# A graph attention kernel on one core: Sign counts, a shorter constants program, tables inside ranking, one block for ranking and attention, spread blank rows, column flags in merge, the output bias by TensorE

## The chip, the core and the metric

The kernel runs on one core of a Trainium2 chip. A core has TensorE (PE, matmuls; PEld is its weight load), VectorE (DVE), ScalarE (ACT), GpSimd (POOL) and SyncE (SP), each with an instruction queue of its own; they work beside each other and wait for each other through semaphores. SP, ACT and POOL issue DMAs, which 16 DMA engines carry out. The metric is the device time of one execution in microseconds, lower is better.

## What is computed

One graph attention layer with a residual and a layer norm over N = 6250 nodes of 128 features and E = 106250 edges, eight heads of 16. The reference, cut to what matters:

```python
q = (x @ q_w.T + q_b).reshape(n, HEADS, HEAD_DIM)   # k and v alike
row, col = edge_index                                # src, dst
scores = jnp.einsum('ehd,ehd->eh', q[row], k[col]) / jnp.sqrt(jnp.float32(HEAD_DIM))
scores = scores + edge_emb @ eb_w.T + eb_b
seg_max = jax.ops.segment_max(scores, row, num_segments=n)
exp_scores = jnp.exp(scores - seg_max[row])
seg_sum = jax.ops.segment_sum(exp_scores, row, num_segments=n)
attn = exp_scores / (seg_sum[row] + 1e-10)
out = jax.ops.segment_sum(attn[..., None] * v[col], row, num_segments=n)
out = out.reshape(n, HIDDEN) @ out_w.T + out_b
x = layernorm(x + out)
```

The edges come sorted by dst and are summed by src, so the kernel sorts them by src first.

## The kernel before

The nodes lie in B = 50 buckets of 127. Edges come in 104 ranking steps (SI) of 8 tiles (G) of 128; sorted, they fill T = 880 tiles, 110 attention steps of 8, every bucket beginning a new tile; what is left over are blank records. Eight programs run in order, each a block that ends with a drain and a barrier over all engines:

- **constants** (L118 to 250): loads src, dst and the weights on SP's queue; DVE splits src into its bucket `hi` and its place `lo` (L214 to 228, on 128 x 832); ACT clears `acc` (L195) and copies src and dst into `meta`; DVE copies the turned weights (to L250).
- **constants2** (L253 to 283): output weights permuted and turned, bias rows spread by PE.
- **prepare** (L320 to 445): counts edges per node and bucket. A step makes one-hots of `lo` (128 x 1024) and of `hi` and multiplies them on PE (L389), 8 matmuls that add up in `cnt_ps`. Rounds of R = 8 steps: DVE makes `hot_lo` in five (L439), ACT in three, `theirs`, by eight Squares (L409) and a Relu over the whole (L417). DVE makes every `hot_hi` (L440). POOL writes blank records and zeros by DMA.
- **tables** (L448 to 516): from the counts, each bucket's first tile and each node's first slot (`start_a`, `start_r`), and `bucket_of` for every tile, as chained DVE instructions between PE matmuls.
- **rank** (L540 to 957): for each step SP loads lo rows and edges; ACT makes one-hots of `lo` both ways (`lo_hots`, L800 to 811) and keeps the turned edges (L819); PE turns edges (L699), counts (L713 to 728), makes edge biases (L743) and slots (L755 to 760); DVE makes row numbers from the slots (L886 to 909); POOL scatters the 8 tiles of records into `sorted_records` (L682). It also projects q, k and v of the nodes. POOL works some steps late: ahead of a step's fifth scatter it waits for `slots_ready`, s + 3.
- **attend** (L968 to 1393): per step SP loads records, POOL gathers k and v rows of the 8 tiles (L1078), PE picks q (L1107), DVE multiplies (L1294) and makes scores and running maxima, ACT exponentiates, PE sums per node (L1139), DVE adds to `acc` (L1285). Sums of a bucket's open ends leave as pieces.
- **merge** (L1393 to 1582): joins pieces of nodes that cross tiles. Flags are rows of [8 x 880] on DVE (L1534 to 1563), between two scans (L1543, L1544); PE turns them into columns (L1493); pieces are scaled, turned, scanned, turned back and scattered by POOL (L1470). POOL adds the two halves of `acc` (L1462) and the output bias to `x_rows` (L1467).
- **finish** (L1585 to 1785): ten steps of five buckets: shares, output projection (L1673), residual, layer norm, store.

The loops run over four (ranking) or two steps per iteration; their first and last steps are written out. Each engine's order is the program's.

Of the kernel before, what the change touches and what calls it, by code (L numbers as in the profile page):

```python
# [23 lines left out]
P = 128  # L24
F32, BF16, I32 = mybir.dt.float32, mybir.dt.bfloat16, mybir.dt.int32
ALU = mybir.AluOpType
# [37 lines left out]
def build(nc, x, src, dst, edge, q_w, q_b, k_w, k_b, v_w, v_b, out_w, out_b, eb_w, eb_b, out):  # L64
# [7 lines left out]
    with ExitStack() as keep:  # L72
# [17 lines left out]
        with ExitStack() as queries:  # L90
            q3 = queries.enter_context(nc.sbuf_tensor("q3", [P, B, 3, D], BF16))
            with ExitStack() as ranks:
                rsb = lambda name, shape, dt: ranks.enter_context(nc.sbuf_tensor(name, shape, dt))
                r = {
                    "meta": rsb("meta", [P, CI, 3], I32),
                    "lo": rsb("lo", [P, CI], BF16), "hi": rsb("hi", [P, CI], BF16),
                    "neg_lo": rsb("neg_lo", [P, CI], F32),
                    "start_a": rsb("start_a", [P, BC], BF16), "start_r": rsb("start_r", [P, BC], BF16),
                }
                constants(nc, c, r, acc, src, dst, q_w, q_b, k_w, k_b, v_w, v_b, out_w, out_b, eb_w, eb_b)  # L100
                cnt = rsb("cnt", [P, BC], F32)
                prepare(nc, c, r, cnt, rec_dram, merge_dram, lo_dram)
                tables(nc, c, r, cnt)
                rank(nc, c, r, q3, edge, x, kv_dram, rec_dram, lo_dram)
            attend(nc, c, q3, acc, kv_dram, rec_dram, piece_dram, ends_dram)
# [12 lines left out]
def constants(nc, c, r, acc, src, dst, q_w, q_b, k_w, k_b, v_w, v_b, out_w, out_b, eb_w, eb_b):  # L118

    with ExitStack() as ctx:  # L120
# [5 lines left out]
        hii = sb("hii", [P, CI], I32)  # L126
        off = sb("off", [P, CI], F32)
        low = sb("low", [P, CI], F32)
        w_raw = sb("w_raw", [P, 5, D], F32)
        b_raw = sb("b_raw", [1, 3 * D + H], F32)  # L130
        w_ps = psum("w_ps", [P, 8, P], F32)
        w_in = sem("w_in")
        idx_in, blank_src, rest_in, split = map(sem, ("idx_in", "blank_src", "rest_in", "split"))
        filled = sem("filled")
        const_done = sem("const_done")
        w_turned = sem("w_turned")
        block = ctx.enter_context(nc.Block())
        @block.sync
        def _(sp):
            sp.dma_start(src_c[:, 0:EC], src[0:EC * P].rearrange("(p j) -> p j", p=P)).then_inc(idx_in, 16)  # L140
            sp.dma_start(dst_c[:, 0:EC], dst[0:EC * P].rearrange("(p j) -> p j", p=P)).then_inc(idx_in, 16)
            sp.wait_ge(blank_src, 2)
            sp.dma_start(src_c[0:REST, EC:EC + 1], src[EC * P:E].rearrange("(p j) -> p j", j=1)).then_inc(rest_in, 16)
            sp.dma_start(dst_c[0:REST, EC:EC + 1], dst[EC * P:E].rearrange("(p j) -> p j", j=1)).then_inc(rest_in, 16)
            for k, w in enumerate((k_w, v_w, q_w, out_w)):
                sp.dma_start(w_raw[:, k, :], w).then_inc(w_in, 16)
            sp.dma_start(w_raw[0:H, 4, :], eb_w).then_inc(w_in, 16)

            sp.dma_start(b_raw[0:1, 0:D], k_b.rearrange("(a n) -> a n", a=1)).then_inc(w_in, 16)
            sp.dma_start(b_raw[0:1, D:2 * D], v_b.rearrange("(a n) -> a n", a=1)).then_inc(w_in, 16)  # L150
            sp.dma_start(b_raw[0:1, 2 * D:3 * D], q_b.rearrange("(a n) -> a n", a=1)).then_inc(w_in, 16)
            sp.dma_start(c["b_out"][:], out_b.rearrange("(a n) -> a n", a=1)).then_inc(w_in, 16)
            sp.dma_start(b_raw[0:1, 3 * D:], eb_b.rearrange("(a n) -> a n", a=1)).then_inc(w_in, 16)
            sp.wait_ge(w_in, 16 * 10)

        @block.gpsimd
        def _(pool):
# [23 lines left out]
                               base=H - G * H, pattern=[[-1, G * H]], channel_multiplier=1).then_inc(const_done, 1)  # L181

        @block.tensor
        def _(pe):
            pe.wait_ge(w_in, 16 * 10)
            pe.wait_ge(const_done, 7)
            for k in range(4):
                pe.transpose(w_ps[:, k, :], w_raw[:, k, :], c["ident"][:])
            pe.transpose(w_ps[:, 4, 0:H], w_raw[0:H, 4, :], c["ident"][0:H, 0:H]).then_inc(w_turned, 1)

        @block.scalar
        def _(act):
            act.wait_ge(filled, 4)
            for m in range(2):
                act.activation(acc[:, m].rearrange("p b w -> p (b w)"), c["ones"][:, 0:1].broadcast_to([P, B * W]),  # L195
                               ACT.Identity, scale=0.0)
            act.wait_ge(idx_in, 32)
            act.wait_ge(rest_in, 32)
            act.copy(r["meta"][:, :, 0], src_c[:])
            act.copy(r["meta"][:, :, 2], dst_c[:])  # L200

        @block.vector
        def _(dve):
# [8 lines left out]
            dve.wait_ge(idx_in, 32)  # L212
            dve.wait_ge(rest_in, 32)
            then(dve.tensor_copy(srcf[:], src_c[:]))  # L214

            then(dve.tensor_scalar(hii[:], srcf[:], 1.0 / BN, 0.5 / BN - 0.5, ALU.mult, ALU.add))
            then(dve.tensor_copy(hif[:], hii[:]))
            then(dve.scalar_tensor_tensor(off[:], hif[:], -float(BN), srcf[:], ALU.mult, ALU.add))
            dve.tensor_scalar(low[:], off[:], 0.0, None, ALU.is_lt)
            then(dve.tensor_scalar(off[:], off[:], float(BN), None, ALU.is_ge))  # L220
            then(dve.tensor_tensor(off[:], off[:], low[:], ALU.subtract))
# [1583 lines left out]
```

## Time and profile before

| what | us |
|---|---|
| median of 3 runs (lowest, highest) | 3242.6 (3240.11, 3244.64) |
| profiled execution | 3269.44 |
| span of its core | 3267.7 |
| constants and constants2 | 21.8 |
| prepare | 133.2 |
| tables | 9.0 |
| ranking | 1448 |
| attention | 1490 |
| merge | 90 |
| finish | 70 |

The mean granted clock of TensorE was 0.71 of full speed. Over the span PE was busy for 59%, DVE and ACT for 50%, POOL for 54%. The stages' times are windows between their barriers (6 us lie between ranking and attention). Shares over the span mix stages with different bounds, so each stage is read in its own window.

### The profile page before, as it was taken

Reading aid. Unit: us, or ns where it says so; the run is one execution under the profiler, and the core shown is the slowest. Engines: PE = TensorE matmul, PEld = TensorE weight load, DVE = VectorE, ACT = ScalarE, POOL = GpSimd, SP = SyncE. Lnnn points to the kernel's source line nnn. Section 1 sums busy time; section 2 is a strip of 40 time slices with the busy share of each in tenths; the row PEclk is TensorE's granted clock in tenths of the full one; section 3 lists DMA queues with packets and bytes.
Section 4 is the critical chain, followed back from the end, with each engine's and each line's share of the span. In section 5 each row is a group of like instructions: output and inputs, shape, how many; then the busy total and the mean of one; then the engine's idle time right before and its main releaser. Section 6 shows DMA issues by size and latency. Waiting matters only on the chain. (4 is left out here: it accounts for less than half of the span.)

```text
span 3267.7 us, 58442 instructions
## 1 busy us (share of the span) xinstructions
PE 1929.3 (59%) x14649; PEld 1517.3 (46%) x14650; DVE 1634.7 (50%) x4834; ACT 1635.1 (50%) x3682; POOL 1780.8 (54%) x1799
## 2 busy tenths in 40 slices
PE   5665566656666556666257676666666656556614
PEld 4544444444444444444135455554555444445513
DVE  6533333333333333333146666666666665665675
ACT  9855555555555555555134454445445444444403
POOL 1034555555555555555656566555665555555365
PEclk9987777777777777777556666667667666666655
DMA  3032222222222222221033333333333333333423
GB/s 152 0 99 70 70 70 70 70 70 70 70 70 70 70 70 70 70 69 55 24 80 85 87 89 88 84 85 82 87 88 82 84 83 82 84 82 86 55 47 91
DMA packets 161592, 245.56 MB, mean 75 GB/s; under 512 B 44655, under 2 KB 104989, under 8 KB 161275
## 3 DMA queue, kind: packets, MB, share of 16 engines
q0 software_dynamic: 70528, 133.75, 16.2%
q1 hardware_dynamic: 84502, 107.97, 11.8%
q10 hardware_dynamic: 6509, 3.20, 0.3%
q8 instruction: 25, 0.41, 0.1%
q14 instruction: 28, 0.23, 0.0%
HBM read 216.08 MB, written 28.70 MB: 75 GB/s over the span
## 5 line engine op out<-in xcount | busy, mean ns | idle before, releaser
L1078 POOL DMA_INDIRECT attend_kv<-kv_rows,attend_rec x880 | 857.5, 974 | 606.2 <-issue 267.1
L682 POOL DMA_INDIRECT sorted_records<-rank_record,rank_row x832 | 814.7, 979 | 640.0 <-PE rank_slot_ps L760 347.7
L1139 PE MATMUL attend_sum_ps<-attend_wv,attend_hot 128*128 128x136 f32 x1760 | 371.9, 383 | 159.7 <-ACT attend_piece L1245 85.8
L1107 PE MATMUL attend_q_ps<-q,attend_hot_t 128*128 x2640 | 331.3, 254 | 198.3 <-issue 193.3
L1139 PEld LDWEIGHTS attend_sum_ps<-attend_wv,attend_hot 128*128 128x128 f32 x1760 | 333.8, 277 | 189.1 <-issue 186.4
L1205 ACT ACTIVATE attend_off<-attend_lo_ps,attend_neg_row 128x512 bf16<-128x512 f32 x220 | 149.9, 681 | 468.9 <-remote 405.1
L1107 PEld LDWEIGHTS attend_q_ps<-q,attend_hot_t 128*128 128x128 bf16 x2640 | 233.0, 109 | 287.2 <-issue 246.0
L870 DVE TENSOR_TENSOR rank_before<-rank_same_ps,below 128x512 bf16<-128x512 f32 x208 | 138.3, 689 | 413.9 <-PE rank_same_ps L728 176.2
L800 ACT ACTIVATE rank_off<-iota_r,neg_lo 128x128 bf16<-128x128 bf16 x832 | 254.3, 390 | 13.9 <-DVE rank_record L947 13.8
L1285 DVE TENSOR_TENSOR acc<-attend_sum_ps,acc 128x136 f32 x880 | 220.2, 295 | 81.6 <-remote 49.2
L1222 ACT CAST attend_hot<-attend_hot_b 128x1024 f32<-128x1024 bf16 x110 | 224.9, 2045 | 23.9 <-DVE attend_hot_b L1351 14.3
L1294 DVE TENSOR_TENSOR attend_prod<-attend_q_ps,attend_kv 128x512 f32<-128x512 f32 x220 | 143.4, 685 | 172.8 <-remote 136.7
L1093 PE MATMUL attend_lo_ps<-identb,attend_row_b 128*128 128x128 bf16 x880 | 119.4, 270 | 186.5 <-issue 100.4
L771 PE MATMUL rank_project_ps<-w_kvq,rank_x_t 128*128 128x256 f32 x100 | 61.0, 714 | 283.2 <-ACT rank_x_t L826 283.2
L886 DVE COPY rank_record<-meta 128x24 int32 (+1 forms) x104 | 18.6, 179 | 416.4 <-PE rank_slot_ps L760 368.5
L743 PE MATMUL rank_bias_ps<-rank_edges_t,w_eb 128*64 128x128 f32 x1664 | 207.7, 278 | 3.7 <-issue 3.7
L743 PEld LDWEIGHTS rank_bias_ps<-rank_edges_t,w_eb 128*64 128x64 f32 x1664 | 181.9, 138 | 21.9 <-issue 21.9
L845 ACT COPY rank_bias_t<-rank_bias_ps 64x128 f32<-64x128 f32 x104 | 26.9, 259 | 321.5 <-remote 286.8
L1329 DVE TENSOR_TENSOR attend_reset<-attend_key_t 64x127 f32<-64x127 f32 x110 | 30.8, 280 | 300.8 <-ACT attend_key_t L1197 260.0
L819 ACT COPY rank_edges_t<-rank_edge_ps 128x512 f32<-128x512 f32 x208 | 113.0, 584 | 118.8 <-PE rank_edge_ps L699 99.4
L1093 PEld LDWEIGHTS attend_lo_ps<-identb,attend_row_b 128*128 128x128 bf16 x880 | 79.6, 121 | 197.2 <-issue 175.4
L771 PEld LDWEIGHTS rank_project_ps<-w_kvq,rank_x_t 128*128 128x128 f32 x100 | 25.0, 311 | 296.4 <-ACT rank_x_t L826 296.4
(273 smaller groups left out, 4474.0 us busy)
## 6 DMA issues: line engine op xcount, KB each, us to landing
rank_edges<-in_edge_attr SPq DMA_DIRECT2D x103, 512.0 KB
rank_lo_rows<-lo_by_tile SPq DMA_DIRECT2D x104, 256.0 KB
attend_kv<-kv_rows,attend_rec POOLq DMA_INDIRECT x880
sorted_records<-rank_record,rank_row POOLq DMA_INDIRECT x832
sorted_records<-prepare_blank POOLq DMA_DIRECT2D x8, 888.0 KB, 11.1
attend_rec<-sorted_records SPq DMA_DIRECT2D x110, 64.0 KB
merge_rows<-prepare_zero POOLq DMA_DIRECT2D x2, 1800.0 KB, 23.3
kv_rows<-rank_kv_out SPq DMA_DIRECT2D x49, 64.0 KB
```

Of the source, the lines that this page charges most:

```text
L682: pool.indirect_dma_start(rec_dram[:, :], bass.IndirectOffsetOnAxis(ap=row[:, v, t:t + 1], axis=0), record[:, v, t, :], None).then_inc(sca ...
L743: mm = pe.matmul(o, c["w_eb"][:, t, :], edges_t[:, u, t, :], start=False, stop=(t == G - 1))
L800: ins = act.activation(off2[:, t, :], c["iota_r"][:], ACT.Square, bias=r["neg_lo"][:, ds(s * G + t, 1)])
L870: dve.tensor_tensor(before[:, u, 4 * q:4 * q + 4, :], same_ps[:, q], bcast(c["below"][:], 1, 4), ALU.mult).then_inc(before_ready, 1)
L1078: pool.indirect_dma_start(kv[:, v, t, :], None, kv_dram[:, :], bass.IndirectOffsetOnAxis(ap=rec[:, v, t, H + 2:H + 3], axis=0)).then_inc(k ...
L1093: mm = pe.matmul(lo_ps[:, t, :], row_b[:, v, 4 * q + t:4 * q + t + 1].broadcast_to([P, P]), c["identb"][:], start=True, stop=True)
L1107: mm = pe.matmul(q_ps[:, q, t, :], hot_t[:, u, 4 * q + t, :], q3[:, ds(bucket[4 * q + t], 1), part, :], start=(part == 0), stop=(part == 2))
L1139: mm = pe.matmul(sum_ps[:, bank, i * W:(i + 1) * W], hot[:, u, t, :], wv[:, v % 4, t, :], start=True, stop=True)
L1205: act.activation(off2[:, q], lo_ps[:], ACT.Square, bias=neg_row[:, 0:1]).then_inc(squared, 1)
L1222: act.copy(hot[:, u], hot_b[:].rearrange("p n t -> p t n")).then_inc(hot_ready, 1)
L1285: dve.tensor_tensor(a, sum_ps[:, b, i * W:(i + 1) * W], a, ALU.add).then_inc(summed, 1)
L1294: dve.tensor_tensor(prod[:, q], q_ps[:, q], kv[:, v, 4 * q:4 * q + 4, 0:D], ALU.mult).then_inc(prod_ready, 1)
```

## The change

- constants takes in constants2; the weights and biases are issued on ACT's queue, ACT makes the copies of weights and biases; src is waited for alone; DVE's split needs fewer instructions (rounding by adding and taking off 1.5 x 2^23); `acc` is no longer cleared here.
- prepare: 8 rounds of 13 steps, ACT's four with Signs into a second sum that is differenced at the end; ACT clears `acc` in eight pieces; a blank record's column of the gathered row holds rows spread over the nodes.
- tables is gone: its first half (`table`) runs at the start of ranking, its second (`bucket_ends`, `tile_buckets`) at the end.
- ranking: POOL clears buffers; the one-hots of `lo` of the first four steps are DVE's; POOL's mid-step wait is for `s + 2`; ranking and attention are one block with a semaphore between them.
- attention: the loop as before, the order in the last four steps altered (PE's sums and ACT's and DVE's parts moved within a step).
- merge: flags as columns of [128 x 7], which PE turns from the loaded ends; DVE adds the halves of `acc`; POOL scatters each tile as it is ready.
- finish: the output bias enters by two bf16 matmuls ahead of the projection's.

The core of the diff:

```diff
+            dve.wait_ge(src_in, 32)
+            then(dve.tensor_copy(srcf[:], src_c[:]))
+            then(dve.tensor_scalar(hif[:], srcf[:], (BN - 1) / 2, 1.0 / BN, ALU.subtract, ALU.mult))
+            then(dve.tensor_scalar(hif[:], hif[:], WHOLE, WHOLE, ALU.add, ALU.subtract))
+            then(dve.scalar_tensor_tensor(low[:], hif[:], -float(BN), srcf[:], ALU.mult, ALU.add))
+            dve.tensor_copy(r["hi"][:], hif[:])
+            dve.tensor_scalar(r["lo"][:], low[:], 1.0, None, ALU.add)
+            dve.tensor_scalar(r["neg_lo"][:], low[:], 1.0, -1.0, ALU.add, ALU.mult)
...
-    R = 8
-    theirs = [1, 4, 6]
+    R = 13
+    theirs = [2, 5, 8, 11]
...
+            pool.iota(blank[:, :, H + 2], [[1, per]], base=0, channel_multiplier=apart).then_inc(zeroed, 1)
...
+                    for t in range(G):
+                        mm = pe.matmul(up_ps[:, 0:BC], up_to[:, i, t, :], hot_hi[:, v, :, t], start=False, stop=False)
...
+            pe.matmul(step_ps[:, 0:BC], step_of[:], up_sum[:], start=True, stop=True).then_inc(stepped, 1)
...
+                for t in range(G):
+                    at = (R * k + theirs[i]) * G + t
+                    ins = act.activation(up_to[:, i, t, :], r["iota_h"][:], ACT.Sign, bias=r["neg_lo"][:, at:at + 1])
...
+                act.activation(half, c["ones"][:, 0:1].broadcast_to([P, half.shape[1]]), ACT.Identity, scale=0.0)
+            act.copy(r["meta"][:, :, 1], r["lo"][:])
...
-                    if t == G // 2 and not until(k, v, 4) and inside(k, v, 3):
-                        pool.wait_ge(slots_ready, s + 3)
+                if t == G // 2 and not until(k, v, 4) and inside(k, v, 2):
+                    pool.wait_ge(slots_ready, s + 2)
...
+        def early_lo(s):
+            if s >= 2:
+                dve.wait_ge(next_ready, s - 1)
+            dve.tensor_tensor(hot_lo[:, s % 2], bcast(c["iota_r"][:], 1, G), bcast(r["lo"][:, s * G:(s + 1) * G], 2, P),
+                              ALU.is_equal).then_inc(lo_ready, 1)
+        def early_lo_t(s):
+            dve.wait_ge(lo_in[s], 16)
+            dve.tensor_scalar(hot_lo_t[:, s], lo_rows[:, s], c["rown"][:, 0:1], None, ALU.is_equal).then_inc(lo_kept, 1)
...
+        next_hi(0, 0)
+        early_lo(0)
+        table()
+        next_hi(0, 1)
...
+            place(s // 4, s % 4, False)
+        tile_buckets()
...
+        pool.wait_ge(handover, 3)
...
-            with pool.Fori(0, B // FB) as i:
-                half = lambda m: acc[:, m, ds(i * FB, FB), :]
-                pool.tensor_tensor(half(0), half(0), half(1), ALU.add)
...
-                residual = x_rows[:, ds(i * FB, FB), :]
-                pool.tensor_tensor(residual, residual, bcast(c["b_rows"][:, 3 * D:], 1, FB), ALU.add)
...
             for j in range(MT):
+                pool.wait_ge(total_kept, j + 1)
                 pool.indirect_dma_start(merge_dram[:, :], bass.IndirectOffsetOnAxis(ap=index[:, j:j + 1], axis=0),
...
+            for m, (by, field) in enumerate(KEYS):
+                for j in range(MT):
+                    at = AT + by + j * P
+                    pe.transpose(col_ps[:, m * MT + j:m * MT + j + 1], ends[0:1, at:at + P, field], c["ident"][0:1, 0:1])
...
+            for i in range(3):
+                dve.tensor_tensor(half(0, i), half(0, i), half(1, i), ALU.add)
...
+            dve.tensor_tensor(carry[:], here, end_b, ALU.is_equal)
...
+                pe.matmul(out_ps[:, 0:4, :], onesb[:], bcast(bias3[:], 1, 4), start=True, stop=False)
+                pe.matmul(out_ps[:, 4:FB, :], onesb[:], bcast(bias3[:], 1, FB - 4), start=True, stop=False)
```

## Rows read from the trace of the kernel before

**Rows 1.** Windows by stage: us, engines' busy us, PE clock, DMA share, GB/s.

```profile
21.80:155.00 133.20, 87.44 (x841) 81.21 (x841) 74.54 (x170) 129.12 (x353) 10.74 (x15) 1.00 0.21 84
...
164.00:1612.00 1448.00, 849.92 (x7426) 658.03 (x7426) 524.35 (x1660) 763.34 (x1710) 814.71 (x832) 0.75 0.24 68
...
1618.00:3108.00 1490.00, 935.94 (x6160) 738.03 (x6160) 912.29 (x2752) 691.79 (x1540) 857.45 (x880) 0.66 0.33 83
3108.00:3198.00 90.00, 13.38 (x53) 8.28 (x53) 64.80 (x41) 4.35 (x3) 58.37 (x30) 0.51 0.20 48
```

**Rows 2.** Groups by line, prepare: count, busy us, mean ns, idle before.

```profile
L409 ACT ACTIVATE prepare_off<-iota_r,neg_lo 128x128 bf16<-128x128 bf16 x312 | 93.7, 387 | 0.0
...
L417 ACT ACTIVATE prepare_hot_of<-prepare_off 128x1024 bf16<-128x1024 bf16 x39 | 39.4, 1041 | 0.0
```

**Rows 3.** Timeline, first 20 us: start, us, engine, line, operation, [wait before].

```profile
0.81 1.28 ACT L195 ACT_TABLE_LOAD   x1 [0.81 <-PEq L1799]
...
2.10 11.63 ACT L195 ACTIVATE acc<-ones 128x6800 f32<-128x6800 f32 x2
...
5.37 0.59 DVE L214 CAST constants_srcf<-constants_src_c 128x832 f32<-128x832 int32 x1 [5.22 <-DMA constants_dst_c<-in_dst]
...
17.63 0.65 DVE L250 COPY w_eb<-constants_w_ps 128x8 f32<-128x8 f32 x8
```

**Rows 4.** Timeline of the start of ranking, 154 to 196 us.

```profile
171.14 1.97 PE L699 MATMUL rank_edge_ps<-ident,rank_edges 128*128 128x128 f32 x8 [8.82 <-DMA rank_edges<-in_edge_attr]
...
178.76 1.94 PE L699 MATMUL rank_edge_ps<-ident,rank_edges 128*128 128x128 f32 x8 [3.55 <-ACT rank_edges_t L819]
...
190.28 0.27 PE L760 MATMUL rank_slot_ps<-ident,rank_bias_t 64*128 64x64 f32 x1
```

**Rows 5.** Timeline of POOL in ranking: the first scatters of three bursts.

```profile
816.13 0.95 POOL L682 DMA_INDIRECT sorted_records<-rank_record,rank_row  x1 [3.02 <-PE rank_slot_ps L760]
...
830.56 0.96 POOL L682 DMA_INDIRECT sorted_records<-rank_record,rank_row  x1 [4.38 <-PE rank_slot_ps L760]
...
843.33 0.95 POOL L682 DMA_INDIRECT sorted_records<-rank_record,rank_row  x1 [2.82 <-PE rank_slot_ps L760]
```

**Rows 6.** Timeline, POOL, end of ranking: first and last of 20 scatters.

```profile
1585.83 0.96 POOL L682 DMA_INDIRECT sorted_records<-rank_record,rank_row  x1 [3.02 <-remote]
...
1609.81 0.95 POOL L682 DMA_INDIRECT sorted_records<-rank_record,rank_row  x1 [0.30 <-issue]
```

**Rows 7.** Timeline of POOL in attention: two gathers four steps apart.

```profile
1902.85 0.94 POOL L1078 DMA_INDIRECT attend_kv<-kv_rows,attend_rec  x1 [1.93 <-remote]
...
1953.74 0.94 POOL L1078 DMA_INDIRECT attend_kv<-kv_rows,attend_rec  x1 [1.91 <-remote]
```

**Rows 8.** Timeline of POOL later in attention: two gathers four steps apart.

```profile
2708.67 0.95 POOL L1078 DMA_INDIRECT attend_kv<-kv_rows,attend_rec  x1 [5.23 <-PE attend_seg_ps L1124]
...
2763.25 0.94 POOL L1078 DMA_INDIRECT attend_kv<-kv_rows,attend_rec  x1 [5.32 <-PE attend_seg_ps L1124]
```

**Rows 9.** Timeline of the end of attention, 3060 to 3109 us.

```profile
3071.78 1.43 POOL L1078 DMA_INDIRECT attend_kv<-kv_rows,attend_rec  x1 [0.30 <-issue]
...
3080.24 1.29 DVE L1294 TENSOR_TENSOR attend_prod<-attend_q_ps,attend_kv 128x512 f32<-128x512 f32 x2 [5.67 <-DMA attend_kv<-kv_rows,attend_rec]
```

**Rows 10.** Timeline of merge, 3098 to 3215 us.

```profile
3113.08 1.71 DVE L1535 TENSOR_TENSOR merge_row_table<-merge_ends 8x879 f32<-8x879 f32 x1
3114.71 17.72 DVE L1536 TENSOR_TENSOR merge_whole<-merge_ends 8x880 f32<-8x880 f32 x1
3115.12 15.75 POOL L1462 TENSOR_TENSOR acc<-acc  x10
...
3134.74 5.05 DVE L1543 TENSOR_TENSOR_SCAN merge_run_max<-merge_reset,merge_top 8x1760 f32<-8x1760 f32 x1
...
3169.35 2.40 PE L1493 MATMUL merge_col_ps<-ident,merge_row_table 8*128 8x8 f32 x21 [33.46 <-DVEq L1564]
...
3187.20 1.00 POOL L1470 DMA_INDIRECT merge_rows<-merge_part,merge_index  x1 [23.80 <-DVE merge_part L1581]
```

More of the change, by code:

```diff
@@ L191, in _ @@
+            pe.matmul(bias_ps[:, 3 * D:], c["ones"][0:1, :], c["b_out"][:], start=True, stop=True).then_inc(bias_spread, 1)
         @block.scalar
         def _(act):
[L193 to L198, printed above, removed]
+            for k, w in enumerate((k_w, v_w, q_w, out_w)):
+                act.dma_start(w_raw[:, k, :], w).then_inc(w_in, 16)
@@ L318, in in_rounds, with prepare @@
             step(k, v)
-def prepare(nc, c, r, cnt, rec_dram, merge_dram, lo_dram):
-    R = 8
-    ours = [v for v in range(R) if v not in (1, 4, 6)]
-    theirs = [1, 4, 6]
+def prepare(nc, c, r, acc, rec_dram, merge_dram, lo_dram):
+    R = 13
+    theirs = [2, 5, 8, 11]
+    ours = [v for v in range(R) if v not in theirs]
     first = lambda k: isinstance(k, int) and k == 0
@@ L335, in prepare @@
     full, left = CI // P, CI % P
-    assert ROWS == P * per * G and B % 2 == 0 and SI % R == 0 and 0 < left
+    apart = (N - per) // P
+    quarter = -(-B // 4)
+    assert ROWS == P * per * G and B % 2 == 0 and SI % (4 * R) == 0 and SI // R == 8 and 0 < left and (P - 1) * apart + per <= N
     with ExitStack() as ctx:
@@ new lines, in step @@
+                    ins = act.activation(up_to[:, i, t, :], r["iota_h"][:], ACT.Sign, bias=r["neg_lo"][:, at:at + 1])
+                ins.then_inc(up_ready, 1)
+            for k in range(SI // R):
+                for i in range(len(theirs)):
+                    step(k, i)
+                if k == 0:
+                    act.wait_ge(lo_turned, 1)
+                    act.copy(lo_cols[:, 0:full, :], lo_ps[:, 0:full, :])
+                    act.copy(lo_cols[0:left, full, :], lo_ps[0:left, full, :]).then_inc(lo_kept, 1)
+                half = acc[:, k // 4, quarter * (k % 4):min(B, quarter * (k % 4 + 1)), :].rearrange("p b w -> p (b w)")
+                act.activation(half, c["ones"][:, 0:1].broadcast_to([P, half.shape[1]]), ACT.Identity, scale=0.0)
@@ new lines, in attend_on_pool, with step @@
+    def attend_on_pool(pool):
+        def step(k, v):
+            s = 4 * k + v
+            if not until(k, v, 4):
+                pool.wait_ge(weighted, s - 3)
+            pool.wait_ge(rec_in[v], 16 * (k + 1))
+            pool.sem_inc(c["carrier"], 1)
+            for t in range(G):
+                if t == G // 2 and not until(k, v, 4):
+                    pool.wait_ge(turned, s - 1)
+                    pool.sem_inc(c["carrier"], 1)
+                pool.indirect_dma_start(kv[:, v, t, :], None, kv_dram[:, :],
+                                        bass.IndirectOffsetOnAxis(ap=rec[:, v, t, H + 2:H + 3], axis=0)
+                                        ).then_inc(kv_in[v], 16)
+        pool.wait_ge(handover, 3)
+        in_fours(pool, step, ST)
@@ L1131, in sums @@
                 pe.sem_inc(c["carrier"], 1)
[L1132 removed]
+            if own:
+                pe.wait_ge(keys_kept, s + 1)
                 pe.sem_inc(c["carrier"], 1)
[L1134 to L1141 removed]
```

1965 lines of the change are left out of this document (988 added, 977 removed).

## The prediction

> **What bounds the kernel now.** I read the table of windows by stage first [rows 1]. Eight programs run one after another, each ended by a drain and a barrier, so the time is the sum of the stages and each has its own bound. Ranking (1448 us) and attention (1490 us) are 90% of the span, yet the change edits mostly the stages around them. Prepare takes 133.2 us with ACT busy for 129.1 of it: it is bound by ACT, with PE at 87.4 and DVE at 74.5 [rows 1]. There the groups by line [rows 2] show ACT doing 312 Squares (93.7 us) and 39 Relus (39.4 us), with no idle time ahead of either. Before prepare, constants is a chain on DVE from 5.37 to 18.3 us, beside ACT's two clears of acc [rows 3], and a second program follows, up to 21.8, where prepare's window begins. The tables program lies between 155.0 and 164.0, and the first slots of ranking are ready only at 190.5 [rows 4].
>
> In ranking the thing to see is the POOL bursts [rows 5]: each starts 3.0 to 4.4 us after the last scatter of the burst before, released by the slots matmul L760. Bursts start 14.43 and 12.77 us apart in turn, 13.6 on average, so neither POOL (8 scatters of 1.26 us, 10.1 us) nor PE alone is full. At its end POOL still has 20 scatters behind the last slots [rows 6], and then come a drain and a barrier, the 6 us between the windows of ranking and attention [rows 1]. Attention has two patterns: 12.72 us per step where gathers run almost through [rows 7], 13.65 where they wait for DVE and PE [rows 8]. Its last gather lands late and holds DVE for 5.67 us [rows 9]. Merge (90 us) is a chain of DVE instructions on 8 partitions; the first scatter stands at its end, 79.1 us after the stage began [rows 10].
>
> **The change part by part**, against the profiled execution's own 3269.4 us (span 3267.7 and 1.7 around it). That execution lies 26.8 us, or 0.8%, above the median of the runs, 3242.6; I take the sum off either.
>
> Constants. The second program goes; the weights come through ACT's queue, so that src and dst are no longer mixed with them; DVE's fourteen instructions on 832 columns become about half of that and eight small copies go to ACT, which no longer clears acc. L214 starts at 5.37 and DVE's list ends at 18.3, 12.9 us [rows 3]. With half the list it would end near 12; ACT, with ten issues, eight copies and two waits for PE, may end somewhat later, and a barrier follows: 21.8 becomes 13.8, **-8** (-5 to -11). ACT's clear (2 x 5.8 us, [rows 3]) moves into prepare and is counted there.
>
> Prepare. Eight rounds of 13 steps replace thirteen of 8. ACT makes 32 of the 104 one-hots and not 39, and each is eight Signs without the Relu. A Square is 93.7/312 = 0.30 us [rows 2]; no row shows a Sign, and one instruction of the same shape is the nearest price. 256 x 0.30 = 77 us, and with the clear in eight pieces (11.63 in two [rows 3], about 12.4) and some 2.5 us of copies, an estimate, ACT has 92 us in place of 129. PE keeps its 104 steps, 87 us when it waits as now; DVE's seven more one-hots make 79. The three stand so close that they will wait for each other, and the new end (sum copied, step matrix, one more matmul) adds 2 to 3 us: I take 97, **-36**. Bounds: 93 if PE and ACT overlap fully (-40), 113 if each of the eight rounds stalls for one more step of eight Signs, 2.4 us (-20). If Sign wants a table of its own, each load is 1.28 us [rows 3]; two of them, 2.6 us, lie in the bound, nothing being the other end.
>
> By the Trainium skill, page "ScalarE: Activation LUTs", section "Table sets: the hidden batching unit", cheap functions stand in every set as filler, and a switch costs about 2.7 us. By the first Sign costs no load; by the second two switches would be an estimated 5.4 us where the row's price gives 2.6.
>
> Tables and the start of ranking. The barrier, the program and DVE's row of tiny instructions (9.0 us, [rows 1]) shrink to a chain of some 4 us that runs while the first edges and lo rows load. Slots of step 0 are ready 35.5 us after prepare's end (190.55 against 155.0). The path then was 9 us of tables; 7.1 until the edges had landed and PE turned the first half (171.14), as SP had waited for two memsets of DVE; 7.6 until the second half (178.76), as ACT made the one-hots of steps 0 and 1 before it took the first; and 11.5 to the slots [rows 4]. Now SP issues at once, POOL clears, and DVE makes the first four steps' one-hots: the load takes 5 and the turns 4 (estimates, the waits named being taken off 7.1 and 7.6), and the 11.5 stays, 21 in all: **-15** (-10 to -18). ACT's first four lists of one-hots are off the ramp, of which I count **-5** (0 to -15), since the early steps already average the 13.6 us of the loop.
>
> End of ranking. Waiting for one step's slots less, POOL runs one step closer: 12 scatters behind the last slots, not 20. Eight of them at (1609.81 - 1585.83)/19 = 1.262 us are **-10** [rows 6]. No block end follows: of the 6 us between the two windows [rows 1] **-5.5** goes. The bucket numbers, now made there on PE and DVE in at most the 9 us of the tables program, are covered by POOL's twelve scatters (15 us); uncovered they would cost those 9. The steady loop I cost at nothing: a burst is still released by a slots matmul, and the row numbers that DVE makes from slots are wanted four scatters (5.05 us) into it; what they come later than that, POOL would wait in every step, and nothing below zero is excluded (rival (a)).
>
> Attention. The body is as before. Blank records pointed all at row 0 and now at rows spread over the nodes; DVE's 5.67 us wait at 3080.24 and some of the earlier ones go: **-6** (-2 to -12). The reordered last steps: 0 (+3 to -3).
>
> Merge. L1535 runs at 3113.08, so ends are there within 5 us of the start. Then come two scans of 5 us, flags on 128 x 7 columns, a dozen short instructions in place of some fifteen rows of L1535's kind (1.71), and 56 + 14 transposes at 2.40/21 = 0.114 us (8 us, most under the scans) [rows 10]. From L1493's end to the first scatter it was 15.4 us (3171.8 to 3187.2, [rows 10]), and that part stays but for the transposes that now start earlier. L1536 took 17.72 us where L1535 took 1.71, while POOL summed acc (15.75) [rows 10]; DVE sums now, ten pieces of at most 1.58 each at POOL's pace, three before the ends have landed, three under transposes, three in the way (3 to 5 us), one behind. 5 + 10 + 5 (flags and exp) + 15 = 35, with the sums in the way about covered by the earlier transposes, so the first scatter comes at about 35 us and not 79: **-44** (-38 to -50). POOL's bias sum, gone too, was hidden.
>
> Against it speaks the Trainium skill, "SBUF — State Buffer", section "A bandwidth-pool intuition that's wrong (but worth ruling out)": DVE instructions in a two-port mode hold up a DMA that POOL issues, 620 ns becoming 3100. By that figure the seven scatters of merge, all under DVE's sums, would be an estimated 17 us later. What the trace shows is smaller: the widest such meeting is a gather of 1.43 us [rows 9] where others take 0.94 [rows 7], so seven would be +3 us; only the last of the ten sums can meet them at all, and this stays within merge's bound.
>
> Finish. Two bf16 matmuls per step lie while PE waits for ACT's copy; nine small instructions of DVE lie under the first load: **0** (-2 to +3).
>
> Sum: -8 -36 -15 -5 -15.5 -6 -44 = **-129.5**. On the median 3113, in a profiled execution 3140.
>
> **The rivals.** (a) *The loops find the faster pattern.* Their period isn't fixed by any full engine. With all of attention at 12.72 and not a mean of about 13.1, 110 x 0.38 = 42 us more go: 3071. For it: a step's slots start in another phase and gathers meet fewer blank rows. Against: the two patterns alternate over the whole stage without a cause that I can see. (b) *Prepare and merge give half.* PE or DVE becomes the bound in prepare (113 us), the sums on DVE and POOL's scatters meet in merge: 20 + 20 us lost, 3153. The three engines' nearness speaks for it. (c) *Slower: both loops lock into the slow pattern.* POOL, a step closer to DVE, meets other work of it; every rank step at 14.43 (+0.83 x 104 = 86) and every attention step at 13.65 (+0.55 x 110 = 60) cost 146, more than the sum: 3259. It decides from 129.5/214 = 0.61 us per step. Against: the release of a burst is unchanged. (d) *The step less of lead buys nothing and the gains of start and end reappear as a wait later*, the loops being bound elsewhere: -15 -5 -10 fall away, 3143.
>
> **How the numbers follow.** Forecast as summed, within some 25 us: 0.56; (a) 0.12; (b) 0.15; (c) 0.06; (d) 0.11. The bounds of the parts alone give about 3085 to 3145. Taking in (b) and (d) above, and (a) below with a little beyond it for a start of ranking at its own end, the range is 3065 to 3165; (c) and what lies further out are left out. A measurement of this kernel can tell about 0.2% (6.5 us) from no change. Faster by more 0.93; within 0.02; slower 0.05: all but (c) are far on the fast side, and the mild half of (c) is no change.
>
> **What would show it.** Prepare's window near 97 us with ACT busy for about 92; the first slots some 21 us after prepare; twelve scatters behind the last slots and a gather within 5 us of the last landing; merge's first scatter near 35 us of its start; POOL's burst spacing still 14.4 and 12.8. The prediction is wrong if burst spacing in ranking or the mean step of attention moved by over 0.3 us, as 0.3 x 214 = 64 us is half the sum.

## The result and the profile after

The changed kernel takes 3129.6 us (median of 10 runs, 3117.2 to 3147.9) beside 3244.8 for the kernel before (10 runs, 3236.4 to 3274.4): ratio 0.9637, 95% interval 0.9603 to 0.9672. The forecast was 3113 in 3065 to 3165, the first of the cases. Ratios and medians here leave out one slow execution, of e3_lead3, which took 3172.4 us, 1.6% over the fastest of that kernel. Its profiled execution took 3140.0 us, 129.5 less than the one that the prediction read.

The table of windows by stage of the changed kernel answers to [rows 1]; columns as there, the engines in the order PE, PEld, DVE, ACT, POOL:

```profile
0.00:11.85 11.85, 3.51 (x9) 2.04 (x10) 7.08 (x22) 4.97 (x12) 5.38 (x19) 1.00 0.29 94
11.85:101.95 90.10, 85.47 (x845) 82.95 (x845) 75.39 (x179) 89.17 (x267) 43.85 (x20) 1.00 0.32 125
101.95:1524.00 1422.05, 851.81 (x7435) 652.84 (x7435) 532.61 (x1681) 743.99 (x1666) 812.26 (x832) 0.75 0.24 69
...
1530.00:3027.00 1497.00, 926.75 (x6160) 737.87 (x6160) 915.46 (x2752) 691.99 (x1540) 854.07 (x880) 0.65 0.32 82
3027.00:3069.60 42.60, 17.82 (x102) 14.11 (x102) 29.69 (x48) 5.46 (x6) 7.27 (x8) 0.50 0.37 104
3069.60:3138.20 68.60, 34.13 (x170) 25.89 (x170) 43.61 (x170) 31.04 (x71) 34.67 (x22) 0.70 0.36 101
```

Prepare is 90.1 us where it was 133.2, and ACT is still busy for nearly all of it, 89.2. Merge is 42.6 and not 90. Attention, with 1497 us, is no shorter. Of prepare, the groups by line (answering to [rows 2]):

```profile
L417 ACT ACTIVATE prepare_up_to<-iota_h,neg_lo 128x128 bf16<-128x128 bf16 x256 | 75.7, 386 | 0.3 <-PEq L145 0.3
...
L376 POOL TENSOR_SCALAR_AFFINE_SELECT prepare_step_of<-prepare_step_of 128x128 f32<-128x128 f32 x3 | 32.6, 10866 | 0.4 <-POOL prepare_step_of L373 0.2
L389 PE MATMUL prepare_up_ps<-prepare_hot_hi,prepare_up_to 128*128 128x52 bf16 x256 | 30.2, 275 | 3.7 <-ACT prepare_up_to L417 3.7
...
L428 ACT ACTIVATE acc<-ones 128x1768 f32<-128x1768 f32 x6 | 10.0, 1670 | 0.0
```

256 Signs take 75.7 us, 0.296 each, what a Square took, with no idle time ahead of them but 0.3 us at the start. The POOL row is a surprise, to which the last section comes back. The timeline of the start of ranking, answering to [rows 4]; prepare ends and ranking begins at 101.95:

```profile
107.38 1.97 PE L645 MATMUL rank_edge_ps<-ident,rank_edges 128*128 128x128 f32 x8 [4.31 <-DMA rank_edges<-in_edge_attr]
...
112.02 1.04 PE L645 MATMUL rank_edge_ps<-ident,rank_edges 128*128 128x128 f32 x8
...
120.99 0.27 PE L706 MATMUL rank_slot_ps<-ident,rank_bias_t 64*128 64x64 f32 x1
```

PE turns the first step's edges 5.4 us into the program and the next step's 4.6 later, and the first slots are ready 19.3 us after prepare, 35.5 before. POOL's timeline in the middle of ranking, the first scatters of three bursts, answering to [rows 5]:

```profile
770.98 0.96 POOL L624 DMA_INDIRECT sorted_records<-rank_record,rank_row  x1 [2.91 <-PE rank_slot_ps L706]
...
785.42 0.96 POOL L624 DMA_INDIRECT sorted_records<-rank_record,rank_row  x1 [4.41 <-PE rank_slot_ps L706]
...
798.43 0.95 POOL L624 DMA_INDIRECT sorted_records<-rank_record,rank_row  x1 [3.07 <-PE rank_slot_ps L706]
```

The bursts start 14.44 and 13.01 us apart, waiting for the same matmul for 2.9 to 4.4 us: the loop is the old one.

The end of ranking must be dated by the engines that wait. PE's row of the last slots matmul lies 10 us ahead of DVE's copies, which wait for its semaphore, and of POOL's last burst; what lies between isn't shown. DVE's timeline of the kernel before, then PE's and DVE's of the changed kernel:

```profile
1585.06 0.18 DVE L886 COPY rank_record<-meta 128x24 int32<-128x24 int32 x1 [10.35 <-remote]
1585.14 0.22 DVE L887 COPY rank_record<-rank_slot_ps 128x64 f32<-128x64 f32 x1
...
1501.89 0.37 PE L706 MATMUL rank_slot_ps<-ident,rank_bias_t 64*128 64x64 f32 x1
...
1512.63 0.18 DVE L840 COPY rank_record<-meta 128x24 int32<-128x24 int32 x1 [10.36 <-remote]
1512.72 0.22 DVE L841 COPY rank_record<-rank_slot_ps 128x64 f32<-128x64 f32 x1
```

Here the second copy takes the slots themselves, and POOL's last burst begins 0.7 us after it in both kernels; "last slots" below means that copy. The view of POOL at ranking's end, answering to [rows 6]; the first row begins the last burst, the second is its last scatter, the third attention's first gather:

```profile
1513.40 0.96 POOL L624 DMA_INDIRECT sorted_records<-rank_record,rank_row  x1 [3.02 <-remote]
...
1527.34 0.96 POOL L624 DMA_INDIRECT sorted_records<-rank_record,rank_row  x1 [0.30 <-issue]
1532.32 0.99 POOL L1085 DMA_INDIRECT attend_kv<-kv_rows,attend_rec  x1 [4.02 <-DMA attend_rec<-sorted_records]
```

Twelve scatters, and 4.0 us behind the last a gather. The timeline of attention's end, answering to [rows 9]: DVE's last product and PE's last sums.

```profile
2995.00 1.28 DVE L1305 TENSOR_TENSOR attend_prod<-attend_q_ps,attend_kv 128x512 f32<-128x512 f32 x2
...
2999.98 3.97 PE L1146 MATMUL attend_sum_ps<-attend_wv,attend_hot 128*128 128x136 f32 x16 [0.73 <-ACT attend_piece L1254]
...
3010.69 3.96 PE L1146 MATMUL attend_sum_ps<-attend_wv,attend_hot 128*128 128x136 f32 x16 [2.91 <-ACT attend_piece L1254]
...
3017.28 6.85 PE L1146 MATMUL attend_sum_ps<-attend_wv,attend_hot 128*128 128x136 f32 x32 [2.62 <-ACT attend_piece L1254]
```

DVE no longer waits for the last gather. But merge starts at 3027.26, 32.3 us after the last product; before, it was 27.8 (3080.24 to 3108.06). Merge's timeline, answering to [rows 10]:

```profile
3027.60 2.34 DVE L1561 TENSOR_TENSOR acc<-acc 128x680 f32<-128x680 f32 x3
...
3031.14 1.85 DVE L1565 TENSOR_TENSOR merge_breaks<-merge_ends 8x880 f32<-8x880 f32 x1 [1.20 <-DMA merge_ends<-segment_ends]
...
3036.44 3.80 DVE L1570 TENSOR_TENSOR_SCAN merge_run_max<-merge_reset,merge_top 8x1760 f32<-8x1760 f32 x1
...
3058.36 1.01 POOL L1488 DMA_INDIRECT merge_rows<-merge_part,merge_index  x1 [30.94 <-DVE merge_part L1623]
```

DVE sums 128 x 680 in 0.78 us, half of the 1.58 that POOL took, no flag takes over 1.9 us, a scan 3.8 and not 5.0, and the first scatter stands 31.1 us after the start.

### The profile page after: what moved, and what is told of

It is laid out like the page before. It is cut to its first block and busy times, and to the rows that moved or that the text cites. A ratio compares the mean times of both kernels' runs of the same rounds, so it can differ in the third digit from the quotient of the medians.

```text
span 3138.2 us, 57891 instructions
## 1 busy us (share of the span) xinstructions
PE 1919.5 (61%) x14721; PEld 1515.7 (48%) x14722; DVE 1604.2 (51%) x4853; ACT 1566.6 (50%) x3562; POOL 1760.9 (56%) x1783
## 3 DMA queue, kind: packets, MB, share of 16 engines
q0 software_dynamic: 70528, 133.75, 16.2%
## 5 line engine op out<-in xcount | busy, mean ns | idle before, releaser
L1114 PE MATMUL attend_q_ps<-q,attend_hot_t 128*128 x2640 | 321.5, 254 | 231.4 <-issue 226.5
L1296 DVE TENSOR_TENSOR acc<-attend_sum_ps,acc 128x136 f32 x880 | 222.1, 296 | 105.7 <-remote 79.4
L758 ACT ACTIVATE rank_off<-iota_r,neg_lo 128x128 bf16<-128x128 bf16 x800 | 244.6, 388 | 0.0
L1231 ACT CAST attend_hot<-attend_hot_b 128x1024 f32<-128x1024 bf16 x110 | 224.9, 2044 | 31.9 <-DVE attend_hot_b L1362 20.7
```

Source lines behind the costliest of these rows:

```text
L758: ins = act.activation(off2[:, t, :], c["iota_r"][:], ACT.Square, bias=r["neg_lo"][:, ds(s * G + t, 1)])
L1114: mm = pe.matmul(q_ps[:, q, t, :], hot_t[:, u, 4 * q + t, :], q3[:, ds(bucket[4 * q + t], 1), part, :], start=(part == 0), stop=(part == 2))
L1231: act.copy(hot[:, u], hot_b[:].rearrange("p n t -> p t n")).then_inc(hot_ready, 1)
L1296: dve.tensor_tensor(a, sum_ps[:, b, i * W:(i + 1) * W], a, ALU.add).then_inc(summed, 1)
```

## The experiments

Most kernels here undo or add one part of the changed kernel. A window or a distance in the trace tells more than the time, since attention differs from one execution to the next (below). Ratios are to the kernel before on the same chip.

**Row 0 again (e1_blank0).**

```diff
-            pool.iota(blank[:, :, H + 2], [[1, per]], base=0, channel_multiplier=apart).then_inc(zeroed, 1)
+            pool.memset(blank[:, :, H + 2], 0).then_inc(zeroed, 1)
```

> The changed kernel with one part undone: blank records point all at row 0 again. Theory of the prediction (gathers of one row are slow, the wait at the end is 5.7 us): the last gathers take longer to land, DVE waits 4 to 7 us for the last of them where the changed kernel waits for none, attention gets 4 to 8 us longer at its end, the median 3132 to 3140 instead of 3130. Rival (the spread rows are no faster, or cost more in the body of attention by touching more rows): the end is the same within 2 us, and the mean step of attention falls by 0.05 us or more.

Measured: 3126.7 us, ratio 0.9659 (0.9612 to 0.9706). The timeline of attention's end, the last gather and the last product:

```profile
2975.68 0.95 POOL L1085 DMA_INDIRECT attend_kv<-kv_rows,attend_rec  x1 [0.30 <-issue]
...
2983.05 1.29 DVE L1305 TENSOR_TENSOR attend_prod<-attend_q_ps,attend_kv 128x512 f32<-128x512 f32 x2 [0.58 <-DMA attend_kv<-kv_rows,attend_rec]
```

The product runs 7.4 us after the issue of the last gather. In the kernel with the old order of the last steps (next) it runs 3.5 us after it, waiting for nothing but that gather. So rows spread over the nodes do land some 4 us sooner. The DMA packets say so too: those of the last 24 gathers took 0.68 to 0.69 us each in this trace and the two of the kernel before, 0.27 to 0.29 in four with spread rows, and 0.24 in mid-stage in all seven. But the end is as long as in the changed kernel (32.3 us behind the last product), and DVE waited only 0.6 us here, not the 4 to 7 expected, as it had other work; over the whole stage its products waited 26.1 us for gathers, 27.2 in the changed kernel. The theory's mechanism is there, its gain isn't: the attention windows of the two (1484.0 and 1497.6 us) differ the other way, by the body of the stage.

**The old order at attention's end (e2_tail).**

```diff
-    past = lambda k, v: fixed(k) and 4 * k + v >= ST
+    past = lambda k, v: False
```

> The changed kernel with the order of attention's last four steps as before. In the changed kernel's trace 32.3 us lie between DVE's last product and the end of attention, where it was 27.8. Theory (the new order makes PE's sums of the last steps wait for pieces that ACT makes only after it has widened the one-hot): back to 27.8, 4 to 5 us less, median near 3125. Rival (the 4.5 us come from the last step having begun earlier, with older work still open behind it): 31 to 33 us as in the changed kernel, and the same time.

Measured: 3133.5 us, ratio 0.9679 (0.9636 to 0.9722); merge starts 26.6 us after the last product and not 32.3. The timeline of DVE's last product and PE's last sums:

```profile
2985.63 1.29 DVE L1305 TENSOR_TENSOR attend_prod<-attend_q_ps,attend_kv 128x512 f32<-128x512 f32 x2 [2.51 <-DMA attend_kv<-kv_rows,attend_rec]
...
2990.63 3.96 PE L1146 MATMUL attend_sum_ps<-attend_wv,attend_hot 128*128 128x136 f32 x16 [0.52 <-ACT attend_piece L1254]
...
2996.89 3.97 PE L1146 MATMUL attend_sum_ps<-attend_wv,attend_hot 128*128 128x136 f32 x16 [1.38 <-ACT attend_piece L1254]
...
3002.19 3.96 PE L1146 MATMUL attend_sum_ps<-attend_wv,attend_hot 128*128 128x136 f32 x16 [1.04 <-ACT attend_piece L1254]
...
3006.95 2.09 PE L1146 MATMUL attend_sum_ps<-attend_wv,attend_hot 128*128 128x136 f32 x16 [0.79 <-ACT attend_piece L1254]
```

The four sums start 5.0, 11.3, 16.6 and 21.3 us after the product; in the changed kernel 5.0, 15.7, 22.3 and, within one row of 32, 26.0. The second waits there for `attend_piece`, which ACT copies only after it has widened the next one-hot. By this pair the reordering costs 5.7 us; over all traces merge starts 30.9 to 32.3 us after the last product in the nine with the new order and 26.3 to 27.9 in the four with the old, 4.5 in the mean. The rival, that the last product merely began earlier, falls: in e7_early2 (below) DVE waits 2.5 us for the last gather, as here, and merge still starts 31.9 us after the product. The time doesn't show the cost, for its spread is larger.

**The old lead (e3_lead3).**

```diff
-                if t == G // 2 and not until(k, v, 4) and inside(k, v, 2):
-                    pool.wait_ge(slots_ready, s + 2)
+                if t == G // 2 and not until(k, v, 4) and inside(k, v, 3):
+                    pool.wait_ge(slots_ready, s + 3)
```

> The changed kernel with POOL's mid-step wait for the slots of step s + 3 as before. Theory of the prediction: the loop's step stays at 13.44 us, 20 scatters and not 12 stand behind the last slots, ranking ends 10.1 us later, median 3140. Rival (the step less of lead also changes the loop): the mean spacing of the slots matmuls moves by 0.1 us or more (10 us over 104 steps), and ranking ends by some other number than 10 later.

Measured: 3135.0 us (three runs, 3121.6 to 3161.2), ratio 0.9691 (0.9604 to 0.9777). POOL's timeline at ranking's end, the first scatter of the last burst and the first gather:

```profile
1513.84 0.96 POOL L624 DMA_INDIRECT sorted_records<-rank_record,rank_row  x1 [2.95 <-remote]
...
1542.73 0.99 POOL L1085 DMA_INDIRECT attend_kv<-kv_rows,attend_rec  x1 [3.92 <-DMA attend_rec<-sorted_records]
```

28.9 us lie between them, against 18.9 in the changed kernel: 10.0 more. The whole stretch from the first slots matmul to attention's first load takes 1418.6 us, 1407.4 to 1413.6 in the seven traces with the changed kernel's ranking. The mean distance of the slots matmuls, without the first and last eight, is 13.68 us, 13.65 in the changed kernel and 13.68 in the first trace of before. The theory holds on both counts, give or take the 6 us by which that stretch varies.

**No lead (e8_lead1).** The same two lines with 1 and `s + 1`.

> The changed kernel with POOL's mid-step wait for s + 1 in place of s + 2, so that POOL scatters a step's eight tiles as soon as their row numbers are there. It tests the margin on which the prediction cost the lead at nothing. Theory (row numbers come some 3 us after the slots; with a step of lead four scatters of 5.05 us cover that, without one POOL stands still for it in every step, and PE's next slots follow 3 us after the burst): the step grows by 2 to 3 us, from 13.66 to 15.7 or more, ranking by 200 to 300 us. Rival (the period is set elsewhere): the step stays within 0.3 us, and 4 scatters instead of 12 behind the last slots make it 8 to 10 us shorter.

Measured: 3291.3 us in one run, beside 3281.0 for the kernel before on this chip, and 1528 us from first to last slots, against 1392. POOL's timeline in mid-ranking:

```profile
715.65 0.96 POOL L624 DMA_INDIRECT sorted_records<-rank_record,rank_row  x1 [0.30 <-issue]
724.31 0.96 POOL L624 DMA_INDIRECT sorted_records<-rank_record,rank_row  x1 [7.70 <-DVE rank_row L863]
...
740.59 0.96 POOL L624 DMA_INDIRECT sorted_records<-rank_record,rank_row  x1 [6.46 <-DVE rank_row L863]
```

POOL now waits for `rank_row` for 6 to 8 us, a wait that the rows of [rows 5] don't have. The step grew by 1.3 us in the mean, unevenly, less than the 2 to 3 expected, yet this undoes the whole change. A lead of one step is what ranking needs; the four scatters do cover the row numbers.

**A Relu more on ACT (e4e_relu).**

```diff
+                act.activation(spare_hot[:, i], c["iota_g"][:].rearrange("p e g -> p (e g)"), ACT.Relu, bias=1.0, scale=-1.0).then_inc(up_ready, 1)
```

> The changed kernel with a Relu over 128 x 1024 into an unused tile behind each of ACT's 32 groups of Signs in prepare, the size of the Relu that the change took away (1.04 us). Theory (ACT sets prepare's time, PE and DVE are hidden): prepare grows by 32 x 0.95 to 1.0, 30 to 33 us, from 90.1 to 120 to 123. Rival (PE with 85 us is as near the bound, and waits hide part of it): 15 to 25 us.

The waits on `up_ready` are counted anew for it. Measured: 3159.0 us in one run, prepare 120.0 us, where the changed kernel has 90.4 from the constants' end (table below): +29.7. The window of prepare, columns as in [rows 1]:

```profile
11.37:131.40 120.03, 89.36 (x845) 81.87 (x845) 77.85 (x179) 119.50 (x299) 22.63 (x20) 1.00 0.24 94
```

PE has the same 104 steps and waits more. ACT has 30.3 us more of busy time, and nearly all of it lengthens the stage. ACT alone set prepare's time in the changed kernel: the mutual waits that the prediction allowed for aren't there.

**POOL sums in merge (e6_poolsum).** DVE's sums taken out, and ahead of POOL's scatters:

```diff
+            for i in range(B // FB):
+                half = lambda m: acc[:, m, i * FB:(i + 1) * FB, :]
+                pool.tensor_tensor(half(0), half(0), half(1), ALU.add)
```

> The changed kernel with the ten sums of the halves of acc in merge back on POOL, at the stage's start. Theory (POOL's sums and DVE's instructions with two SBUF inputs exclude each other, as L1536 with its 17.72 us showed): one of DVE's first flags takes 12 us or more, the first scatter comes at 43 to 48 us of the stage and not at 31.1, merge lasts 54 to 60 and not 42.4. Rival (POOL and DVE work beside each other, the 17.72 us had another cause): DVE has 7 us less work, the first scatter comes at 27 to 31, no instruction of DVE over 4 us.

Measured: 3150.1 us in one run; the first scatter 39.6 us into merge, 31.1 in the changed kernel, and merge 50.6, 42.4 there. The timeline of merge:

```profile
3028.95 27.59 POOL L1488 TENSOR_TENSOR acc<-acc 128x680 f32<-128x680 f32 x10
...
3035.33 3.22 DVE L1567 TENSOR_TENSOR merge_breaks<-merge_ends 8x880 f32<-8x880 f32 x1
...
3053.38 1.60 DVE L1588 TENSOR_TENSOR merge_flag<-merge_cols 128x7 f32<-128x7 f32 x1
...
3068.40 1.01 POOL L1491 DMA_INDIRECT merge_rows<-merge_part,merge_index  x1 [11.85 <-DVE merge_part L1620]
```

Both slow down: POOL's ten sums take 27.6 us, where they took 15.75 in [rows 10], and DVE's flags 3.2 and not 1.8; even flags of seven columns take 1.6 where 0.15 is enough. So they do exclude each other, but here in turn, instruction by instruction, not one DVE instruction behind all ten as L1536 in [rows 10]. Why it lost every turn there wasn't tried. The price was 8.5 us, half of what the 17.72 suggested and less than the expected 12 to 17.

**One block or two (e5_blocks).** Ranking and attention each in a `with nc.Block()` of its own.

> The changed kernel with ranking and attention as two blocks, each ended by a drain and a barrier, as before. Theory of the prediction (the block's end costs 5.5 us of its own): from POOL's last scatter to SP's first load of records 7.9 us as in the kernel before, not 2.3. Rival (what is waited for is the landing of the last scatters, which the semaphore waits for too): 3 us or less.

Measured: 3162.2 us in one run (c2_after on the same chip: 3151.9). POOL's timeline, last scatter and first gather:

```profile
1534.27 0.96 POOL L620 DMA_INDIRECT sorted_records<-rank_record,rank_row  x1 [0.30 <-issue]
1544.76 1.00 POOL L1081 DMA_INDIRECT attend_kv<-kv_rows,attend_rec  x1 [9.53 <-DMA attend_rec<-sorted_records]
```

10.5 us lie between the starts of the two, 5.0 in the changed kernel: the block's end costs 5.5. From the last scatter to the first load of records it is 7.9 us, 2.3 in the changed kernel, as the theory has it.

**Two early steps (e7_early2).** `EARLY = 2`, and ACT's wait for slots four steps back left out in the first four steps.

> The changed kernel with only the first two ranking steps' one-hots made by DVE, the third and fourth by ACT. It tests the 5 us that the prediction gave to the ramp behind the first slots. Theory (nothing lies there, the early steps are held by the same period as the rest): first slots 19 to 20 us after prepare, and from first to last slots 1378 to 1387 us, the spread of the seven traces so far. Rival (the ramp is bound by ACT): the first eight spacings of the slots matmuls are 5 us or more longer in sum.

Measured: 3145.2 us in one run; first slots 19.9 us after prepare, 1388.0 us from first to last slots, the first eight distances of DVE's copies of the slots 105.7 us in sum where the changed kernel has 103.8 and c2_after 105.3. Nothing of 5 us lies in the ramp.

**Both kernels once more (c1_before, c2_after).**

> The kernel before once more, for a second trace of it. The trace that the prediction rests on had 3269 us where the median is near 3244, and the sum of the stages' differences is 129.5 us where the medians differ by 115. Theory (the loops' own pattern differs from execution to execution, the stages around them do not): constants, prepare, tables, merge and finish within 0.5 us of the first trace, attention 10 to 25 us shorter than its 1490. Rival (that execution was slow throughout): every stage shorter by about 0.8%, prepare by 1 us, merge by 0.7.

> The changed kernel once more, timed in more rounds and with a second trace. Theory (the stages outside the loops gain 129 us, attention's body varies by some 15 us between executions): the same stage windows within 0.5 us, attention between 1480 and 1500, ratio 0.960 to 0.966. Rival (the medians' 115 us are right and part of the 129 is a trait of two traces): a stage outside the loops differs by 2 us or more from the first trace.

c1_before took 3248.1 us. c2_after was timed with a kernel before of 3281.0 on its chip: 3151.9, ratio 0.9622 (0.9593 to 0.9651). The two aren't a pair on one chip: where c1_before ran, the kernel before has a median of 3250.8. By the starts of each stage's first rows, in us:

| stretch | before, first trace | c1_before | changed | c2_after |
|---|---|---|---|---|
| constants | 21.6 | 21.6 | 11.6 | 11.5 |
| prepare | 133.5 | 133.5 | 90.4 | 90.4 |
| prepare's end to first slots matmul | 35.2 | 35.8 | 19.0 | 18.7 |
| first slots matmul to last slots (DVE's copy) | 1394.9 | 1388.7 | 1391.7 | 1390.2 |
| last slots to attention's first load | 32.6 | 32.6 | 16.9 | 23.4 |
| attention's first load to last product | 1462.5 | 1448.6 | 1465.4 | 1488.4 |
| last product to merge | 27.8 | 26.3 | 32.3 | 31.1 |
| merge | 90.2 | 90.2 | 42.4 | 42.3 |
| finish | 69.5 | 69.1 | 68.6 | 68.7 |

All but the two loops are the same to about half a us, apart from 1.5 at attention's end and 6.5 at ranking's. In c2_after the last slots are there before POOL asks for them, so that 17 scatters and not 12 lie behind them; that is the sign that its rival named, and attention's window there, 1519.5 us, is outside the expected 1480 to 1500. Attention's body moved by 14 us between two executions of the kernel before and by 23 between the two of the changed one. Outside the loops the change takes 129.2 us in the first pair of traces and 123.0 in the second. The medians differ by 115.2 in the first timing and by 129.0 on c2_after's chip. The kernel's own spread covers that gap; where in attention it comes from stays open.

**A version ahead of both (best1).** The old order at attention's end, and acc cleared by one POOL memset in prepare instead of ACT's eight pieces (the order's line is that of e2_tail):

```diff
+            pool.memset(acc[:], 0.0)
...
-                act.activation(half, c["ones"][:, 0:1].broadcast_to([P, half.shape[1]]), ACT.Identity, scale=0.0)
```

> The changed kernel with attention's last four steps in the old order and with acc cleared in prepare by one POOL memset instead of by ACT. Theory: 5.7 us less at attention's end, as measured with the order alone; in prepare ACT has 13 us less and PE, with 85 us of work, becomes the bound: 86 to 88 in place of 90.1. Together 8 to 10 us less than the changed kernel, ratio to the kernel before about 0.961. Rival (the memset and DVE's instructions get in each other's way): DVE's one-hots in prepare go above 0.69 us on average and prepare is as long as before or longer, 5 us less in all.

Measured: 3121.3 us, ratio 0.9621 (0.9577 to 0.9666). Its window of prepare:

```profile
11.46:97.00 85.54, 84.39 (x845) 83.70 (x845) 74.28 (x179) 77.21 (x259) 75.76 (x21) 1.00 0.33 131
```

Prepare is 85.5 us with PE busy for 84.4: the bound has moved to PE. 4.8 us there and 4.3 at attention's end (27.9 behind the last product) are gone in the windows; by time alone it can't be told from the changed kernel.

## Why the prediction held, and where it missed

- **Constants** -8 was -10.0.
- **Prepare** -36 was -43.1. The mechanism, Signs at a Square's price and no Relu, was right. The mis-sized term is the 5 us that the three engines were to lose by waiting for each other and the 2 to 3 us of ACT's total: ACT ran through (89.2 busy of 90.1), and e4e_relu showed that 30.3 us more on it cost 29.7. The Trainium skill's page "ScalarE: Activation LUTs" ("Table sets: the hidden batching unit") has cheap functions as filler in every set; the trace agrees as far as Sign goes: the changed kernel loads tables twice, as before, and none ahead of a Sign.
- **Start of ranking** -15 was -16.2. The row at 178.76, which the prediction takes for the second half of the first edges, is the next step's: each row of eight transposes is a whole step. The distances in its sum stand all the same. **The ramp**, -5, was nothing: from first to last slots it is 1391.7 and 1390.2 against 1394.9 and 1388.7, and with two early steps in place of four 1388.0. The text had the reason itself: the early steps already kept the loop's period.
- **End of ranking** -10 and -5.5 were -15.7 together in the first pair and -9.2 in the second, where POOL no longer waited for the last slots. Each stood up alone: +10.0 with the old lead, +5.5 with two blocks. The bucket numbers were hidden. The loop at nothing: 13.65 us against 13.68.
- **Attention** -6 is the step that failed, by sign. Blank rows spread out do land sooner, but the prediction took the whole of DVE's wait for the gain. With row 0 alone put back (e1_blank0) DVE waited 0.6 us, as it had other work; with the old order the wait fell from 5.7 and 4.7 us in the two traces of before to 2.5 and 2.6 in e2_tail and best1, so that 2 to 3 us of the 6 were there. What the body of the stage gained or lost beside that is hidden in its own spread. The last steps' order, costed at 0 (+3 to -3), took 4.4 us in the first pair of traces, 4.5 in the mean of all and 5.7 when undone alone. Read at the row: ACT's pieces, for which PE's next sums wait, were put behind a cast of 2 us and the wait for its input.
- **Merge** -44 was -47.8. The first scatter came at 31.1 us and not 35: DVE's sums took 0.78 to 0.86 us and not up to POOL's 1.58, and the scans 3.8 each and not 5. The seven scatters, which the prediction saw at risk beside DVE's sums, took 8.0 us from the first to the last start where they had taken 7.6. The 17.72 us row was read for the right mechanism; what POOL's sums would cost now is 8.5 us.
- **Finish** 0 was -0.4 to -0.9.
- **The rivals.** Prepare bound by PE (b) came only in best1, where it gains. The fast and slow patterns of attention (a, c) are both still there: distances of four steps under 12.9 us a step and over 13.4 are found in all four traces. Their mean step is 13.29 and 13.16 us in the two of before, not the 13.1 that (a) counts from, and 13.31 and 13.52 in those of the changed kernel. The second pair thus meets the prediction's own sign of being wrong, a mean step moved by over 0.3 us; but over the eleven traces of the changed kernel and its variants it runs from 13.17 to 13.52, so the sign is smaller than the spread. Of (d) only the ramp came true.
- **The total.** The clear misses, -6 for +4.4 and -5 for nothing, were outweighed by constants, prepare and merge. That the parts come to 129.2 in the first pair, beside 129.5 forecast, is luck; on the medians the gain is 115.2, and the forecast lay 16.6 us too low.

## What to carry to other kernels

Where a kernel is a row of stages, cost each by its own bound, and compare stages, not totals: here attention's loop alone varies by 14 to 23 us from execution to execution, and every edit of 5 or 10 us was plain in a window of the trace and lost in the time. Date an event by the engines that wait for it: by PE's own row the last slots would lie 10 us too early. A lead between two engines can be shortened until the later one waits for what the earlier has just made; one step further cost more than all that was won. A reorder that looks free at a loop's tail must be followed through each engine's queue: what is moved behind a long instruction takes everyone who waits for it along.

## What the runs showed of the hardware

The timeline of POOL, in the constants program of the kernel before and in prepare of the changed kernel:

```profile
3.69 0.28 POOL L172 TENSOR_SCALAR_AFFINE_SELECT ident<-ident 128x128 f32<-128x128 f32 x1
...
23.63 31.21 POOL L376 TENSOR_SCALAR_AFFINE_SELECT prepare_step_of<-prepare_step_of 128x128 f32<-128x128 f32 x1 [0.16 <-POOL prepare_step_of L373]
```

An affine select over 128 x 128 takes 0.28 us alone, and the first of three in prepare 31.2, where DVE made one-hots from two SBUF inputs without a pause; the other two took 0.55 and 0.84, so the mean of 10.9 in the row of L376 above hides one long stall. In e4e_relu the first took 10.6 us and in best1 51.5, and in both it ended at DVE's first idle time since it began, of 0.26 and 0.12 us. In the changed kernel no such idle time is recorded, and what let it through isn't shown. The Trainium skill, "SBUF — State Buffer", section "Who interferes with whom", says that a DVE instruction with two SBUF inputs contends with a GpSimd instruction that reads SBUF, not with one that only writes. The traces agree on both sides: best1's memset of 128 x 13600 took 11.5 us beside the same one-hots, no slower per element than the 3.2 us for 3600. The engine that suffers differs: DVE's L1536 in [rows 10], both in turn in e6_poolsum, POOL almost alone in prepare. It cost nothing here, as the step matrix is wanted only at prepare's end.

Gathers whose records all point at one row take longer to land: packets of 0.68 to 0.69 us each against 0.27 to 0.29 with the rows spread (e1_blank0 above).
